# Edge rows laid out by partition within each chunk, and one transfer of 8192 B rows per chunk

## What was changed

The host puts the edge array into another order before the launch: within each chunk, the rows that one partition holds lie side by side. Each chunk is then one transfer with one row of 8 x 1024 B per partition, into the same places of the ring as before. The last sixteen chunks load 112 partitions and not 128, in one transfer and not four; the tail chunk keeps its order and loads 112 partitions in its whole groups. The waits count 16 per chunk. What the engines compute is the same.

```diff
@@ -126,7 +126,6 @@
     LAST_EDGES = LAST_P * SUBTILES
     LAST_GROUP = LAST_P * ROWS_PER_PART
 
-    LOADED = 16 * CHUNK_GROUPS
     E_LAST = FOURS * CHUNK_EDGES
     CHUNKS = FOURS + -(-(E - E_LAST) // LAST_EDGES)
     FULL_CHUNKS = CHUNKS - 1
@@ -418,15 +417,11 @@
             def load_chunk(c, s, groups, parts, done):
                 if parts == P:
                     rows = edges[bass.ds(c * CHUNK_EDGES, CHUNK_EDGES), :]
-                    sp.dma_start(ring8[:, s].rearrange("p (g k) f -> p g (k f)", g=groups),
-                                 rows.rearrange("(g p k) f -> p g (k f)", g=groups, p=P)).then_inc(done, 16)
-                    return
-
-                for g in range(groups):
-                    e0 = c * LAST_EDGES + (E_LAST - FOURS * LAST_EDGES + g * LAST_GROUP)
-                    sp.dma_start(ring[:, s, g].rearrange("p k f -> p (k f)"),
-                                 edges[bass.ds(e0, P * ROWS_PER_PART), :].rearrange("(p k) f -> p (k f)", p=P)
-                                 ).then_inc(done, 16)
+                else:
+                    rows = edges[bass.ds(c * LAST_EDGES + (E_LAST - FOURS * LAST_EDGES), LAST_EDGES), :]
+
+                sp.dma_start(ring8[0:parts, s].rearrange("p t f -> p (t f)"),
+                             rows.rearrange("(p t) f -> p (t f)", p=parts)).then_inc(done, 16)
 
             sp.dma_start(dst_one[0:TWOS, :], dst[0:TWOS * CHUNK_EDGES].rearrange("(c e) -> c e", e=CHUNK_EDGES)
                          ).then_inc(dst0_in, 16)
@@ -448,8 +443,8 @@
                 whole = E_TAIL + TAIL_WHOLE * LAST_GROUP
                 for g in range(TAIL_WHOLE):
                     e0 = E_TAIL + g * LAST_GROUP
-                    sp.dma_start(ring[:, s, g].rearrange("p k f -> p (k f)"),
-                                 edges[e0:e0 + P * ROWS_PER_PART, :].rearrange("(p k) f -> p (k f)", p=P)
+                    sp.dma_start(ring[0:LAST_P, s, g].rearrange("p k f -> p (k f)"),
+                                 edges[e0:e0 + LAST_GROUP, :].rearrange("(p k) f -> p (k f)", p=LAST_P)
                                  ).then_inc(done, 16)
                 sp.dma_start(ring[0:TAIL_PARTS, s, TAIL_WHOLE].rearrange("p k f -> p (k f)"),
                              edges[whole:E, :].rearrange("(p k) f -> p (k f)", k=ROWS_PER_PART)).then_inc(done, 16)
@@ -1286,8 +1281,7 @@
             def window_sums(b, h, i, groups, parts):
                 per = SUBTILES // groups
                 pe.wait_ge(hot_ready, b * 2 + 2)
-                trips = FOURS // UNROLL
-                loaded = i * 16 + 16 if parts == P else i * LOADED + (LOADED + trips * 16 - trips * LOADED)
+                loaded = i * 16 + 16
                 pe.wait_ge(edge_in[h * 2], loaded)
                 if groups == 2:
                     pe.wait_ge(edge_in[h * 2 + 1], i * 16 + 16)
@@ -1299,7 +1293,7 @@
                 for j in range(2):
                     tail = not before(b * 2 + j, FULL_CHUNKS)
                     if j == 1:
-                        pe.wait_ge(edge_in[h * 2 + 1], loaded - (16 * (CHUNK_GROUPS - TAIL_GROUPS) if tail else 0))
+                        pe.wait_ge(edge_in[h * 2 + 1], loaded + (16 * (TAIL_GROUPS - 1) if tail else 0))
                     for n in range(per):
                         for g in range(TAIL_GROUPS if tail else groups):
                             rows = TAIL_PARTS if tail and g == TAIL_WHOLE else parts
@@ -1427,9 +1421,9 @@
                 with pe.Fori(0, FOURS) as c:
                     far_chunk(c, halves_of, (P, P), lambda c: c * 16 + 16)
                 with pe.Fori(FOURS, FULL_CHUNKS) as c:
-                    far_chunk(c, halves_of, (LAST_P, LAST_P), lambda c: c * LOADED + (FOURS * 16 + LOADED - FOURS * LOADED))
+                    far_chunk(c, halves_of, (LAST_P, LAST_P), lambda c: c * 16 + 16)
                 far_chunk(FULL_CHUNKS, [range(0, UNROLL), range(UNROLL, UNROLL + ROWS_PER_PART)], (LAST_P, TAIL_PARTS),
-                          lambda c: FOURS * 16 + (FULL_CHUNKS - FOURS) * LOADED + 16 * TAIL_GROUPS)
+                          lambda c: 16 * (FULL_CHUNKS + TAIL_GROUPS))
                 pe.wait_ge(gen_group, CHUNKS + 1)
                 with pe.Fori(0, L1_TILES) as i:
                     pe.wait_ge(gen_h1, i + 1)
@@ -1637,8 +1631,22 @@
     import concourse.bacc as bacc
     from concourse.bass_utils import run_bass_kernel_spmd as run
 
+    def by_partition(rows, groups, parts):
+
+        f = rows.shape[1]
+        per = SUBTILES // groups
+        return rows.reshape(-1, groups, parts, per, f).transpose(0, 2, 1, 3, 4).reshape(-1, f)
+
+    edges = np.asarray(inputs['edge_attr_256'])
+    two, four = TWOS * P * SUBTILES, FOURS * P * SUBTILES
+    last = four + (TRIPS * UNROLL - 1 - FOURS) * LAST_P * SUBTILES
+    laid = dict(inputs)
+    laid['edge_attr_256'] = np.concatenate([
+        by_partition(edges[:two], 2, P), by_partition(edges[two:four], CHUNK_GROUPS, P),
+        by_partition(edges[four:last], CHUNK_GROUPS, LAST_P), edges[last:]])
+
     nc = bacc.Bacc("TRN2", target_bir_lowering=False, num_devices=1)
-    arrays = {f"{n}_in": np.ascontiguousarray(inputs[n]) for n in _INS}
+    arrays = {f"{n}_in": np.ascontiguousarray(laid[n]) for n in _INS}
     args = [nc.dram_tensor(n, a.shape, mybir.dt.from_np(a.dtype), kind="ExternalInput").ap()
             for n, a in arrays.items()]
     out = nc.dram_tensor("result", inputs['x'].shape, F32, kind="ExternalOutput").ap()
```

## The program it belongs to

```python
aggr = jax.ops.segment_sum(edge_features, receivers_idx, num_segments=num_vertex)
collected = jnp.concatenate([vertex_features, aggr], axis=-1)
h = jax.nn.relu(collected @ W1 + b1)
h = jax.nn.relu(h @ W2 + b2)
return h @ W3 + b3
...
x = x + _L0_gnn_ref(_layernorm(x, axis=-1), edge_attr_256, edge_index, ...)
x = x + _L0_ffn_ref(_layernorm(x, axis=-1)[None], ...)[0]
```

## Where the time went without the edit

| | |
|---|---|
| time, median of 3 runs | 634.09 us (633.94 to 634.98) |
| profiled execution, span | 633.5 us |
| TensorE (PE) busy | 591.2 us, 93% |
| VectorE (DVE) busy | 374.8 us, 59% |
| share of the last-ending chain: PE / DMA | 76% / 18% |
| of it, DMA of edge rows | 15% |
| DMA packets, bytes | 131499, 140.46 MB |
| edge loads of 1024 KB | 84, 8.3 us from issue to landing (median) |
| edge loads of 256 KB | 62, 4.9 us |

### Profiler output for the unedited kernel

How to read it: one execution, slowest core, us unless ns; L and a number is a source line. 1 busy time by engine, 2 the same in 40 slices (tenths; PEclk the granted TensorE clock), 3 DMA queues, 4 the chain that set the end, 5 groups by cost and what they waited for, 6 DMA issues and landing times.

```text
span 633.5 us, 11346 instructions
## 1 busy us (share of the span) xinstructions
PE 591.2 (93%) x3335; PEld 345.1 (54%) x3335; DVE 374.8 (59%) x1040; ACT 351.5 (55%) x498; POOL 229.6 (36%) x303
## 2 busy tenths in 40 slices
PE   5679999979998999999999899999999998999996
PEld 2455555544554555555469543333334433888885
DVE  6745455343574656646356788888888887322221
ACT  5145656522212221232223479999999986777772
POOL 4345555600000000000042656666666664695000
PEclk7699999998999999999999899999999999999999
DMA  8999999999999999999112145656575663011112
GB/s 302 380 396 398 400 409 409 370 366 375 350 356 371 383 374 363 373 375 364 45 46 53 27 88 111 116 110 117 110 117 111 114 118 66 26 74 74 74 74 81
DMA packets 131499, 140.46 MB, mean 222 GB/s; under 512 B 83995, under 2 KB 86001, under 8 KB 131461
## 3 DMA queue, kind: packets, MB, share of 16 engines
q1 hardware_dynamic: 130645, 139.72, 67.7%
q10 hardware_dynamic: 816, 0.26, 0.2%
HBM read 114.29 MB, written 6.40 MB: 191 GB/s over the span
## 4 chain that ended last, share of the span: by engine, by line
PE 76%; DMA 18%; DVE 2%; SPq 1%; issue 1%; ACT 0%; POOL 0%; DVEq 0%
DMA ring_mem<-edge_attr_in 15%; PE ps L1623 13%; PE ps L1558 13%; PE ps L1534 13%; PE ps L1283 11%; PE ps L1319 7%; PE ps L1404 7%; PE ps L1325 6%; DMA x_sb<-x_in 3%; PE ps L1314 2%; PE ps L1396 1%; SPq L421 1%; DVE ring_mem L1158 0%; DVE ring_mem L1156 0%; PE ps L1610 0%
## 5 line engine op out<-in xcount | busy, mean ns | idle before, releaser
L1029 DVE TENSOR_TENSOR big<-big,ps 128x64 f32 x319 | 70.6, 221 | 101.7 <-PE ps L1314 58.2
L1283 PE MATMUL ps<-ring_mem,side 128*32 128x256 f32 (+1 forms) x1596 | 104.3, 399 | 24.7 <-DMA ring_mem<-edge_attr_in 22.4
L1558 PE MATMUL ps<-side,ring_mem 128*128 128x512 f32 x196 | 95.3, 610 | 3.5 <-ACT ring_mem L789 3.5
L1283 PEld LDWEIGHTS ps<-ring_mem,side 128*32 128x32 f32 (+1 forms) x1596 | 51.7, 113 | 61.6 <-issue 31.9
L1623 PE MATMUL ps<-side,ring_mem 128*128 128x256 f32 x360 | 77.9, 379 | 0.0
L1623 PEld LDWEIGHTS ps<-side,ring_mem 128*128 128x128 f32 x360 | 68.4, 190 | 9.3
L734 ACT ACTIVATE side<-ps 128x512 f32<-128x512 f32 (+1 forms) x50 | 25.6, 512 | 85.2 <-PE ps L1283 84.9
L671 POOL TENSOR_TENSOR ring_mem<-ring_mem 128x512 f32<-128x512 f32 x48 | 61.3, 1276 | 30.0 <-DVE ring_mem L1170 30.0
L869 ACT ACTIVATE ring_mem<-big 128x1024 uint16 (+1 forms) x45 | 60.6, 1356 | 15.7 <-PE ps L1623 15.7
L631 POOL MEMSET ring_mem<- 128x128 f32 x1 | 0.2, 205 | 179.5 <-PE ps L1283 179.5
L1558 PEld LDWEIGHTS ps<-side,ring_mem 128*128 128x128 f32 x196 | 34.3, 192 | 56.1 <-issue 29.0
(11 more groups left out here) (141 smaller groups left out, 832.3 us busy)
## 6 DMA issues: line engine op xcount, KB each, us to landing
ring_mem<-edge_attr_in SPq DMA_DIRECT2D x84, 1024.0 KB, 8.3
ring_mem<-edge_attr_in SPq DMA_DIRECT2D x62, 256.0 KB, 4.9
x_sb<-x_in SPq DMA_DIRECT2D x16, 384.0 KB, 5.8
result<-x_sb SPq DMA_DIRECT2D x16, 384.0 KB
ring_mem<-ring_mem SPq DMA_TRANSPOSE x49, 2.4
big<-side SPq DMA_TRANSPOSE x49, 3.1
side<-L_gnn_W_in SPq DMA_DIRECT2D x2, 256.0 KB, 6.5
ring_mem<-L_ffn_W_x_in SPq DMA_DIRECT2D x2, 256.0 KB, 3.7
```

The lines of the kernel that those rows point to most:

```text
L1029: dve.tensor_tensor(win, win, found[:, :, q * WINDOW:(q + 1) * WINDOW], ALU.add).then_inc(groups_added, 1)
L1283: return mm(ps[q * WINDOW:(q + 1) * WINDOW, SUM_BANKS[h], col:col + F], lhsT=hot[0:parts, h * 2 + j, t, :], rhs=ring8[0:parts, h * 2 + j, ...
L1558: last = mm(ps[:, s % 2, :], lhsT=xn_t[:, s % 2, k, :], rhs=wc[:, k, :], start=(k == 0), stop=(k == KF - 1))
```

## Expected

In the first 312 us the DMA was taken to set the pace early, TensorE later and behind. Savings of about 4.7 us and about 3 us summed to about 7.5 us, giving 626.5 us, between 619.5 and 633.0 us.

## On the chip

Faster: a run takes 0.86% less time than it did.

The changed kernel is faster: the ratio to the kernel before is 0.9914, 95% interval 0.9893 to 0.9935, so about 628.7 us against 634.15 us (median of six runs, 633.87 to 634.99). Three of the six runs of the changed kernel, at 637 to 645 us, count as slow and are left out of the ratio; the median of all six is 633.6 us.

The account below looks back on a forecast made before the run.

Parts of the forecast that it names:

- The DMA bounds the first 135 us, and larger rows move faster: Edge loads, 60 to 135 us: DMA full at 388 to 405 GB/s; rows of 8192 B would reach about 426 GB/s.
- A gain of 0.26 us per batch, 4.7 us up to 135 us: 18 batches, 20 to 135 us: a batch's edges take 4.9 us, not 5.2 us; about 4.7 us saved.
- About 3 of the 5.2 us of waits for edge rows behind 135 us go: Stretch with 2048 B rows after 135 us: the DMA gains a margin, removing about 3 us of TensorE's waits.
- Fewer issues and fewer bytes in the last sixteen chunks give nothing, as TensorE is the limit there: Last sixteen chunks: fewer issues and 12% fewer bytes save nothing, since TensorE is the limit.
- Everything behind 312 us stays: Behind the edge loads, after 312 us: all time is TensorE's and does not change.

## Afterwards

### Why the prediction held in its time and missed a step

The main cause of the outcome: rows of 8192 B let the DMA deliver edges faster where it set the pace, which brought 8.2 us by the first of the last sixteen chunks; and the last sixteen chunks, now loaded over 112 partitions, gave 5.35 us of it back, as a packet of the same size took 473 ns there and not 309 ns. The prediction was 626.5 us; the ratio of 0.9914 makes it 628.7 us.

- *The DMA bounds the first 135 us, and larger rows move faster.* Right, and shown by the period: in the changed kernel with 128 partitions in its last loads, rows of 4096 B put back in chunks 0 to 39 alone took the period of a batch from 5.95 to 6.08 us, the rate from 60 to 90 us from 412 to 407 GB/s, and the median time up by 2.1 us (626.88 to 629.0 us).
- *A gain of 0.26 us per batch, 4.7 us up to 135 us.* Too large. It put rows of 8192 B at 426 GB/s, and the trace shows 418 GB/s from 60 to 90 us and 404 GB/s from 90 to 135 us. A batch gained 0.15 us in the middle of the stretch, and the lead at batch 19 was 2.8 us.
- *About 3 of the 5.2 us of waits for edge rows behind 135 us go.* Too small: from batch 19 to batch 31 the lead grew by another 5.2 us. The 5.2 us of waits understate what the slower rate cost, because in that trace TensorE ran at a mean granted clock of 0.68 from 143 to 151 us (0.50, the lower of its two levels, 1.2 GHz, up to 147 us) and so waited less. In the kernel before with only its last loads cut to 112 partitions the clock stayed at 1.00, and these waits were 7.1 us from 135 to 260 us, against 2.2 us in the changed kernel. That fall of the clock was no part of the lead: batch 31 began at 201.3 us without it and at 201.9 us with it, so the DMA was the limit up to there. No run shows either that the change keeps the clock up: from 131 to 143 us TensorE was busy for 7.65 of 12 us in the kernel before, where the clock fell, for 7.21 us in the one with only its last loads cut, where it did not, and for 8.75 us in the changed kernel, where it did not.
- *Fewer issues and fewer bytes in the last sixteen chunks give nothing, as TensorE is the limit there.* This step failed. TensorE was the limit only as long as the loads kept their rate. Over 112 partitions they moved 268 to 279 GB/s with the DMA engines full, in place of 360 to 378 GB/s, and TensorE waited: batch 42 to 49 took 46.10 us and not 40.75 us. With 128 partitions put back there alone it took 40.75 us, without a wait for edge rows, and the kernel 626.88 us (its ratio of 0.9891 and the 0.9914 of the changed kernel have intervals that overlap, so the 5.35 us rest on the traces). With the old rows and the old four transfers, 112 partitions alone made the kernel before slower by a ratio of 1.0079 (1.0045 to 1.0112), at 296 GB/s.
- *Everything behind 312 us stays.* The work did, but the traced execution of the kernel before lost some 2.5 us at a mean granted clock of 0.66 between 358 and 368 us, and that of the changed kernel did not. No run shows that the change caused it: both had the same 2.88 us of idle time of TensorE just ahead.

So the mechanism of the early gain was right, but the time lay in the range partly by luck: the two mis-sized gains offset each other (8.2 us by batch 42, against about 7.5 us in the sum, whose terms add up to 7.7), and of the 5.35 us that were not forecast as lost, 2.5 us came back in the traced executions through a clock that was not forecast either.

Part of why the smaller transfer is the slower one can be read with the help of the Trainium skill. By the Trainium skill, page "SBUF — State Buffer", section "Door 1: The DMA port swizzle", the partitions of a transfer share 16 ports, and partitions 96 to 111 lie on the same ports as 64 to 79. By that table the fullest ports still take eight rows at 112 partitions, so my estimate from that page is that the transfer takes as long as one of 128, 7/8 of the rate: 366 GB/s from the 418 of this trace. The measured 276 GB/s over the stretch from 262 to 290 us is lower, so the full ports alone are not the price. By the Trainium skill, page "DMA: Bandwidth & Descriptors", section "Why a DMA increments its semaphore by 16 and not by 1", a transfer goes to the largest number of engines up to 16 that divides its rows: for 112 partitions all 16, with seven rows each. The trace agrees that all 16 are busy, with a DMA share of 1.01 to 1.03. That engines with seven rows each get into one another's way at the ports would fit both, but it wasn't tried: shown is that the partition count does it, not how.

### What to carry to other kernels

Cutting the bytes of a transfer by using fewer partitions can cost more than it saves: load all 128 partitions, with rows that nobody reads, if memory allows. Where a trace shows the DMA engines full, judge a change of the transfers by GB/s at a share of 1.0 for each shape of transfer, the small and late ones too, and call a stage bound by an engine only as long as the transfers under it keep their rate. Follow the start of each batch through both traces: a net difference of 5 us here was 8 us won, 5 us lost, and 2.5 us of a clock that the change is not shown to have touched.

### What the runs showed of the hardware

- The rate of full DMA engines by row, on 128 partitions with other loads between: 368 GB/s at 2048 B (180 to 220 us), 402 to 407 GB/s at 4096 B and 412 to 418 GB/s at 8192 B (60 to 90 us).
- On 112 partitions, with the engines as full: 296 GB/s at 2048 B, and at 8192 B 313 GB/s from 252 to 260 us and 268 to 279 GB/s from 260 to 292 us. From 262 to 290 us a packet of 8192 B took 473 ns in place of 309 ns, and one of 2048 B 118 ns in place of 84 ns (medians). The larger row is no remedy there.
